# One reduction into PSUM in place of two halving additions, in the sums of expert results

## The diff under test

Both blocks of a pair are reduced over the four result rows in one operation, which reads `y_pair` with the row index innermost and writes 128 x (2, 256) sums to PSUM bank 3. It stands where `pair_half` stood, ahead of the low part of the activations, and it frees the buffer (`pair_used`) itself. `sum_pair` is then one addition from PSUM to the residual, before the statistics. The semaphore `pair_halved` goes.

```diff
--- before.py
+++ after.py
@@ -229,7 +229,7 @@
             tile_in0 tile_in1 tile_in2 tile_in3 t_mm t_h t_l gu_mm g_silu e_mul at_mm a_h a_l y_mm
             y_evac y_id_done y_sent0_0 y_sent1_0 y_sent2_0 y_sent3_0 y_sent4_0 y_sent5_0 y_sent0_1 y_sent1_1 y_sent2_1 y_sent3_1
             y_in0 y_in1 y_in2 y_in3 y_in4 y_in5 y_in6 y_in7 y_in8 y_in9 y_in10 y_in11 y_in12 y_in13 y_in14 y_in15
-            pair_in0 pair_in1 pair_halved pair_added pair_used0 pair_used1 y_paired y_total
+            pair_in0 pair_in1 pair_added pair_used0 pair_used1 y_paired y_total
             cut_done
             token_no_ready pick_step picked o_bn o_agg o_norm o_ready o_done o_done_dve stored""".split()
         s = {n: sem(n) for n in names}
@@ -399,6 +399,8 @@
             return c % 2
         DT_BANK = 2
         SPARE_BANK = 6
+        SUM_BANK = 3
+        assert all(a < b for a, b in zip(SUM_QUADS[:-1], HALF_QUADS[1:])) and LATE_TABLE + 1 < HALF_QUADS[0]
 
         def dt_bank(t, c):
 
@@ -2063,18 +2065,19 @@
                 V.tensor_tensor(a_lo[:, :], psum[:, 4, :], f32(a_hi[:, :]), ALU.subtract).then_inc(s["a_l"], 1)
 
 
-            def pair_half(i):
-                y = y_pair[i % 2]
+            summed = psum[:, SUM_BANK, :].rearrange("p (b d) -> p b d", d=D)
+
+            def sum_results(i, blocks):
+
                 at_least(dve, f"pair_in{i % 2}", 32 * (i // 2 + 1))
-                V.tensor_tensor(y[:, :, 0:2, :], y[:, :, 0:2, :], y[:, :, 2:4, :], ALU.add).then_inc(s["pair_halved"], 1)
+                V.tensor_reduce(summed[:, blocks, :], y_pair[i % 2][:, blocks, :, :].rearrange("p b k d -> p b d k"),
+                                axis=AX_X, op=ALU.add).then_inc(s[f"pair_used{i % 2}"], 1)
 
             def sum_pair(i):
-                y, x2 = y_pair[i % 2], res[:, 2 * i:2 * i + 2, :]
-                at_least(dve, "pair_halved", i + 1)
-                V.tensor_tensor(y[:, :, 0, :], y[:, :, 0, :], y[:, :, 1, :], ALU.add).then_inc(s["pair_added"], 1)
+                x2 = res[:, 2 * i:2 * i + 2, :]
+                at_least_alone(dve, f"pair_used{i % 2}", (i // 2 + 1))
+                V.tensor_tensor(x2, x2, summed[:, :, :], ALU.add).then_inc(s["pair_added"], 1)
                 at_least(dve, "pair_added", i + 1)
-                V.tensor_tensor(x2, x2, y[:, :, 0, :], ALU.add).then_inc(s[f"pair_used{i % 2}"], 1)
-                at_least_alone(dve, f"pair_used{i % 2}", i // 2 + 1)
                 for b in range(2 * i, 2 * i + 2):
                     V.bn_stats(o_stats[:, b, :], res[:, b, :]).then_inc(s["o_bn"], 1)
                 if i > 0:
@@ -2186,7 +2189,7 @@
                     for k in range(KD):
                         turned_low(j, u + 2, k)
                 if q in HALF_QUADS:
-                    pair_half(HALF_QUADS.index(q))
+                    sum_results(HALF_QUADS.index(q), slice(0, 2))
                 late_first(q)
                 if q == 0:
                     pick_top(NT - 1)
@@ -2281,7 +2284,7 @@
             each_quad(iteration)
 
             for i in range(len(SUM_QUADS), BLOCK_PAIRS):
-                pair_half(i)
+                sum_results(i, slice(0, 2))
                 sum_pair(i)
             pick(SENT + 1)
```

## The program it belongs to

```python
cw = (jax.nn.one_hot(topk_idx, E, dtype=topk_w.dtype) * topk_w[..., None]).sum(1)   # 4 of 16 experts per token
hg = jnp.einsum('nh,eih->nei', xf, Wg)
hu = jnp.einsum('nh,eih->nei', xf, Wu)
act = jax.nn.silu(hg) * hu
y = jnp.einsum('nei,ne,ehi->nh', act, cw, Wd)
shared = jax.nn.silu(xf @ Ws_g.T) * (xf @ Ws_u.T) @ Ws_d.T
y = y + shared
...
x = _layernorm(x + y, axis=-1)
```

## Where the time went without the edit

| | before |
|---|---|
| time, median of 3 runs | 547.85 us (547.72 to 548.23) |
| profiled execution: its time, its span | 546.51 us, 544.8 us |
| TensorE matmul busy | 516.6 us (95%) |
| VectorE busy | 415.6 us (76%) |
| ScalarE busy | 376.4 us (69%) |
| GpSimd busy | 328.0 us (60%) |
| share of the chain that ended last | TensorE 67%, sync queue 11%, VectorE 6%, ScalarE 5% |
| mean granted TensorE clock | 0.994 |

### One profiled run, no edit

One profiled execution on the slowest core, in us unless ns is written; L12 is line 12 of the kernel. 1 busy time (PEld: TensorE's weight loads), 2 busy tenths in 40 slices (PEclk: granted clock), 3 DMA queues, 4 the chain that ended last, 5 costly groups with the idle time before them and its releaser, 6 DMA issues.

```text
span 544.8 us, 11730 instructions
## 1 busy us (share of the span) xinstructions
PE 516.6 (95%) x3157; PEld 443.4 (81%) x3157; DVE 415.6 (76%) x1111; ACT 376.4 (69%) x961; POOL 328.0 (60%) x361
## 2 busy tenths in 40 slices
PE   5898899999999999999998999999999999999894
PEld 4687486786877868778676889999999999999783
DVE  4887598897997979989796847544444488879975
ACT  5694867949668486683745467778777787877563
POOL 4512013128657486576877777777777777777720
PEclk9999999999999999999999999999999999999998
DMA  7994403224233342312399867987676799997896
GB/s 170 308 256 170 163 39 118 78 83 142 78 131 115 116 143 76 133 71 102 107 316 380 284 203 256 297 263 215 198 225 193 262 309 339 342 307 266 292 370 241
DMA packets 70151, 111.06 MB, mean 204 GB/s; under 512 B 12260, under 2 KB 53477, under 8 KB 69576
## 3 DMA queue, kind: packets, MB, share of 16 engines
q1 hardware_dynamic: 56856, 74.36, 43.4%
q0 software_dynamic: 12672, 35.67, 17.6%
q10 hardware_dynamic: 560, 0.27, 0.2%
HBM read 61.63 MB, written 49.69 MB: 204 GB/s over the span
## 4 chain that ended last, share of the span: by engine, by line
PE 67%; SPq 11%; DVE 6%; ACT 5%; issue 5%; DMA 5%; POOL 0%; ACTq 0%; POOLq 0%; DVEq 0%
PE psum L792 8%; PE psum L733 5%; PE psum L735 5%; PE psum L734 5%; PE psum L986 5%; PE psum L988 5%; PE psum L987 5%; PE psum L970 4%; PE psum L862 4%; PE psum L767 4%; SPq L461 3%; PE psum L1010 3%; PE psum L1011 2%; PE psum L1012 2%; DMA gu_hi_buf<-w_hi_now 2%
## 5 line engine op out<-in xcount | busy, mean ns | idle before, releaser
L665 POOL DMA_INDIRECT x_buf<-row,row_id x128 | 129.1, 1009 | 51.3 <-issue 35.9
L657 POOL TENSOR_TENSOR m<-xc,zs 128x512 f32<-128x512 f32 x32 | 41.4, 1316 | 93.1 <-DVE shift L1530 55.0
L986 PE MATMUL psum<-ew_gu_hi,t_hi 128*128 x286 | 83.5, 292 | 0.4 <-issue 0.4
L988 PE MATMUL psum<-ew_gu_hi,t_lo 128*128 x286 | 80.8, 282 | 0.0
L987 PE MATMUL psum<-ew_gu_lo,t_hi 128*128 x286 | 80.8, 282 | 0.0
L1452 DVE SCALAR_TENSOR_TENSOR xc<-psum,cw_taps,xc 128x511 f32<-128x511 f32 (+2 forms) x96 | 70.8, 739 | 6.2 <-ACT halo_x L1121 4.8
L722 POOL DMA_INDIRECT y_buf<-y_out,y_ids x56 | 58.1, 1038 | 16.9 <-issue 13.6
L792 PE MATMUL psum<-wout,m 128*128 128x256 f32 x256 | 57.3, 382 | 1.1 <-DVE m L1487 0.6
L2058 DVE TENSOR_TENSOR e_act<-g_act,psum 128x512 f32<-128x512 f32 x36 | 24.5, 682 | 44.1 <-ACT g_act L1290 41.9
L792 PEld LDWEIGHTS psum<-wout,m 128*128 128x128 f32 x256 | 48.0, 190 | 10.0 <-DVE sp L1479 3.1
L733 PE MATMUL psum<-x_hi,win_hi 128*128 128x512 f32 x128 | 53.1, 415 | 2.5 <-issue 1.2
(11 more groups left out here) (256 smaller groups left out, 1398.5 us busy)
## 6 DMA issues: line engine op xcount, KB each, us to landing
tiles_in<-x_buf SPq DMA_DIRECT2D x143, 144.0 KB
y_pair<-y_buf SPq DMA_DIRECT2D x20, 512.0 KB, 6.4
y_in<-y_buf SPq DMA_DIRECT2D x12, 512.0 KB, 6.5
xT<-in_x_T SPq DMA_DIRECT2D x8, 512.0 KB, 4.1
xtok<-in_x_tok SPq DMA_DIRECT2D x8, 512.0 KB, 3.6
gu_hi_buf<-w_hi_now SPq DMA_DIRECT2D x8, 512.0 KB, 4.1
x_buf<-pad_row SPq DMA_DIRECT2D x17, 144.0 KB
raw_gu<-in_wg_T SPq DMA_DIRECT2D x16, 128.0 KB, 3.4
```

The source lines that it names most:

```text
L665: nc.gpsimd.indirect_dma_start(out=x_buf, out_offset=bass.IndirectOffsetOnAxis(ap=row_id[t % ROWS][:, b, k:k + 1], axis=0), in_=row[t % RO ...
L986: pe.matmul(o, t_hi[par][:, k, r], w_hi, start=k == 0, stop=False)
L988: mm = pe.matmul(o, t_lo[par][:, k, r], w_hi, start=False, stop=k == KD - 1)
```

## On the chip

Run time went up by 2.5%.

| | before | after |
|---|---|---|
| time, median of 8 runs | 548.50 us (547.72 to 549.53) | 561.48 us (560.30 to 564.53) |
| ratio to before | | 1.0248, 95% interval 1.0225 to 1.0272 |
| span of the profiled execution | 544.8 us | 560.6 us |
| TensorE matmul busy | 516.6 us (95%) | 520.7 us (93%) |
| VectorE busy | 415.6 us (76%) | 433.3 us (77%) |

What follows compares the result with a forecast made beforehand. TensorE was taken to set the time, 5.6 us per group of four tiles, VectorE counting only where TensorE waits for it. 1.1 - 0.3 = 0.8 us longer gave 548.6 us, between 547.5 and 550.0.

Steps and rivals of the forecast that it cites:

- the price of the reduction: On VectorE ahead of the low part: 1.1 ns an element and 0.14 us fixed, so 2.3 us for 2048 elements.
- Hidden in the steady groups: In steady expert groups the low part slips by 1.1 us at no cost, being needed 2.1 us later; backlog 1.6 us.
- The slip in the group with the norm steps: In the group at 495 us, with almost no slack, the 1.1 us slip reaches TensorE nearly whole.
- loss of 0.8 us: Whole kernel: 1.1 us of slip less 0.3 us taken back where TensorE already idled later, so 0.8 us longer.
- The other side: At the tail: last pair loads leave 1 to 5 us earlier, giving about 546.5 us; faster by over 0.2% had 0.10.

## Looking back

### Why the prediction was wrong

**The main cause.** The reduction reads four rows that lie 1024 bytes apart in SBUF, in turn, and took 3.83 us on VectorE where the two additions took 1.90 us. TensorE, which sets the time here, then stood still for VectorE in the groups with a reduction. With the same reduction over four neighbouring values (which adds up the wrong values and serves only to measure) it took 2.29 us, and the kernel 548.2 us, as before the change (ratio 1.0004, 0.9986 to 1.0022), instead of 561.5 us. That one difference is the whole loss of 13 us.

**The step that failed: the price of the reduction.** The prediction took 1.1 ns a value and 0.14 us fixed from two reductions of the kernel before, and put 2.3 us on 2048 values. Neither stood for the new one: the one of 128 values reads PSUM and only two values in turn for each sum, and the one of 64 reads neighbouring values in SBUF. Four rows in turn had no row to be priced from, and the prediction did not allow for a price above its line. The line of the estimate was right for neighbours (2.28 us) and 1.5 us short for rows. The Trainium skill, page "SBUF — State Buffer", section "Door 1: The DMA port swizzle", says that SBUF is read in lines of 16 bytes and that each access which crosses to a new line pays. The runs agree in part: four values 8 bytes apart took 2.28 us and four 16 bytes apart 3.91 us, but two rows 1024 bytes apart, where each value lies in another line than the one before, took 1.24 us for 1024 values (1.28 us in another run), full speed. The measurement decides, and the crossing alone is not what costs.

**Hidden in the steady groups: right at 2.3 us, wrong at 3.8 us.** The prediction held that a low part later by 1.1 us costs nothing in the groups without norm steps: it counted 2.1 us of room behind the low part until TensorE takes it up for the down multiplication and a backlog of 1.6 us, for which it names no row. The real reduction moved the low part by 2.6 us (3.83 less 1.22), and VectorE's work for three groups grew to 17.9 us where TensorE needs 16.9. TensorE then stood still for the low part nine times, up to 1.6 us and 9.0 us in all, and three groups took 19.7 us instead of 16.9 us. With the reduction at 2.29 us none of these nine was left; the only wait for a low part was one of 0.6 us behind them, for the last down multiplications, where the changed kernel waited 2.0 us. The error of 1.5 us in one duration thus turned a slack into a wait in nearly every group that had a reduction.

**The slip in the group with the norm steps: smaller than predicted, and not to be told from nothing in the time.** The prediction held that a slip of 1.1 us reaches TensorE nearly whole there, and put the whole loss of 0.8 us on it. With the fast reduction VectorE's product came 6.02 us after the one before it (494.02 to 500.04) instead of 5.44 us (492.86 to 498.30), and TensorE took the products up 5.79 us apart (494.99 to 500.78) instead of 5.39 us (493.65 to 499.04): it lost 0.4 us there, 0.2 us of it as a wait for the product. The forecast loss of 0.8 us lies inside the interval of that run (-0.8 to +1.2 us), so the times neither confirm nor refute it. In the changed kernel TensorE waited 1.4 us for the low part there and 0.6 us for the product.

**The other side, a shorter tail by earlier loads of the last pairs: the loads left earlier, the time did not fall.** With two additions in the reduction's place, which keep the early release, the last load was issued at 500.3 us instead of 503.2. The stretch from the first of the last down multiplications to the end took 32.3 us (515.27 to 547.6) instead of 32.7 us, and the kernel took 547.85 us, ratio 1.0004 (0.9991 to 1.0017).

**What the prediction left out: the clock behind the waits.** At the end of the expert stage TensorE had been busy for 4.0 of 6 us, and in the next 4 us its granted clock was 0.60 in the mean, between its two levels of 1.2 and 2.4 GHz, where it had been 1.00 before the change. From the last down multiplications to the end it took 33.9 us instead of 32.7 us, and 32.6 us with the fast reduction, where the clock stayed at 1.00. This is one profiled execution of each.

### What to carry to other kernels

Take an operation's price from a row with the same engine, the same memory and the same order of reading; two rows that share only the name of the operation give a line through the wrong points. One operation over an inner index that steps through four rows is no bargain against two additions over whole rows: 3.8 us against 1.9 us for 2048 values. Slack in a loop whose engines hand over group by group is slack per group: with the slow reduction moved behind the low part the same work cost 576.9 us instead of 561.5, as TensorE then waited for the product behind it (21.9 us in all) and its clock fell as well (0.92 in the mean from 436 to 500 us). So look at what stands right behind the longer operation and who waits for it.

### What was not expected of the hardware

- VectorE read 2048 values of SBUF in 2.28 us when four values in turn lay 4, 8 or 12 bytes apart, and in 3.7 to 3.9 us when they lay 16, 64, 1020 or 1024 bytes apart; PSUM or SBUF as the destination made no difference (3.86 and 3.87 us).
- Two rows in turn cost nothing extra (1.24 and 1.28 us for 1024 values), three rows little (1.93 us for 1536, where halfway between the fast forms of 1024 and 2048 values lies 1.76 us), four rows 0.7 us for 1024 values (2.01 us), and eight or sixteen places no more than four (3.84 and 3.82 us for 2048).
- A plain copy of 512 values from four rows in turn took 1.09 us, from two rows 0.70 us, in order 0.68 us: it is the read that is slow and not the reduction. Why four places are slow and two are not stays open.
